# Filling VectorE's input ahead of GpSimd's, and taking two VectorE chunks ahead of GpSimd's first

## What was changed

On ScalarE, in all the places where the two fills of a stage follow each other, that of xk0 (VectorE's input) comes first and that of half1 (GpSimd's) second. On TensorE, a large stage of any period but the first takes VectorE's chunks 0 and 1, and then GpSimd's chunk 0, where it took GpSimd's chunk 0 and then VectorE's 0 and 1; the rest of the order stands.

```diff
-PE_ORDER_POOL_FIRST = [("g", 0), ("v", 0), ("v", 1), ("g", 1), ("v", 2), ("v", 3), ("both", 4)]
+PE_ORDER_VEC_FIRST = [("v", 0), ("v", 1), ("g", 0), ("v", 2), ("g", 1), ("v", 3), ("both", 4)]
...
             def period(w):
                 before = When(w.tc - 1, w.u)
-                fill_half1(w, 1)
                 fill_x0(w, 0)
                 fill_xk0(w, 1)
+                fill_half1(w, 1)
                 relu(before, 5)
...
                 fill_x0(w, 2)
+                fill_xk0(w, 3)
                 fill_half1(w, 3)
-                fill_xk0(w, 3)
                 fill_xk1(w, 3)
                 relu(w, 1)
...
             def rest(w):
                 relu(w, 2)
+                fill_xk0(w, 4)
                 fill_half1(w, 4)
-                fill_xk0(w, 4)
                 fill_xk1(w, 4)
                 relu(w, 3)
+                fill_xk0(w, 5)
                 fill_half1(w, 5)
-                fill_xk0(w, 5)
                 fill_xk1(w, 5)
                 relu(w, 4)
...
+            fill_xk0(end, 1)
             fill_half1(end, 1)
-            fill_xk0(end, 1)
...
-                order = ... PE_ORDER_POOL_FIRST if w.tc > 0 else ...
+                order = ... PE_ORDER_VEC_FIRST if w.tc > 0 else ...
```

More of the change, by code:

```diff
@@ L746, in stage @@
                 out = acc[acc_of(w, k)]
-                order = PE_ORDER0 if layer == 0 else PE_ORDER_POOL_FIRST if w.tc > 0 else PE_ORDER_FIRST if k == 3 else PE_ORDER
+                order = PE_ORDER0 if layer == 0 else PE_ORDER_VEC_FIRST if w.tc > 0 else PE_ORDER_FIRST if k == 3 else PE_ORDER
                 for pos, (who, c) in enumerate(order):
@@ L787, in last_stage @@
                 outs = [acc[acc_of(w, 1)][:, 0:BLK // 2], xk0[1][:, 0:BLK // 2]]
-                for pos, (who, c) in enumerate(PE_ORDER_POOL_FIRST):
+                for pos, (who, c) in enumerate(PE_ORDER_VEC_FIRST):
                     if who != "g":
@@ L803, in last_stage @@
                     for i, h in parts:
-                        first, end = pos == 0 and i == 0, pos == len(PE_ORDER_POOL_FIRST) - 1 and i == n - 1
+                        first, end = pos == 0 and i == 0, pos == len(PE_ORDER_VEC_FIRST) - 1 and i == n - 1
                         lo = BLK // 2 * h
```

## What the kernel has to compute

```python
x0 = embeddings                      # (2048, 32, 16)
xk = x0
for W in (W0, W1, W2):               # (32, 32, 64), (32, 64, 64), (32, 64, 64)
    xk = relu(einsum('bmd,bhd,mhk->bkd', x0, xk, W))
    outs.append(sum(xk, axis=2))
return concatenate(outs, axis=1)     # (2048, 192)
```

## Baseline

| what | before |
|---|---|
| time, median of 3 | 1019.42 us (1018.48 to 1019.57) |
| profiled execution: time, span | 1019.42 us, 1017.6 us |
| TensorE (PE) busy, granted clock | 1010.9 us (99%), 1.000 |
| VectorE (DVE) busy | 923.6 us (91%) |
| GpSimd (POOL) busy | 888.1 us (87%) |
| ScalarE (ACT) busy | 744.9 us (73%) |
| GpSimd idle before its products, for ScalarE's half1 | 105.7 us |
| VectorE idle before its products, for ScalarE's xk | 58.7 us |
| TensorE's share of the chain that ended last | 96% |

### Its profile

The page is one execution under the profiler, slowest core; times in us unless marked ns, Lnnn a source line. Parts: engine busy times, 40 slices in busy tenths (PEclk is TensorE's granted clock), DMA queues, the critical chain, the costliest instruction groups (busy, mean ns, idle before and its releaser), DMA issues.

```text
span 1017.6 us, 16305 instructions
## 1 busy us (share of the span) xinstructions
PE 1010.9 (99%) x4796; PEld 345.9 (34%) x4796; DVE 923.6 (91%) x524; ACT 744.9 (73%) x1256; POOL 888.1 (87%) x225
## 2 busy tenths in 40 slices
PE   9999999999999999999999999999999999999998
PEld 3333433333333333333333333333333333333334
DVE  6899998999989999899989989899898998999986
ACT  4777777777777768778687687786777767777772
POOL 5998979789797897978979788897989979899695
PEclk9999999999999999999999999999999999999999
DMA  9999394793938939298483975919669195792500
GB/s 221 233 230 228 82 226 103 165 222 77 232 80 186 211 87 230 59 205 191 110 188 81 227 169 129 232 37 227 147 153 223 43 228 125 173 203 66 125 0 8
DMA packets 66878, 156.75 MB, mean 154 GB/s; under 512 B 27776, under 2 KB 28160, under 8 KB 66816
## 3 DMA queue, kind: packets, MB, share of 16 engines
q1 hardware_dynamic: 65824, 154.72, 68.0%
q10 hardware_dynamic: 992, 1.44, 0.7%
HBM read 154.53 MB, written 1.57 MB: 153 GB/s over the span
## 4 chain that ended last, share of the span: by engine, by line
PE 96%; DMA 2%; SPq 2%; DVE 1%; issue 0%; ACT 0%
PE acc L772 67%; PE last_two L772 26%; DMA x0rot<-xt 2%; SPq L264 1%; PE acc L846 1%; PE xk L811 1%; PE acc L811 1%; DVE zv L479 0%; SPq L281 0%; SPq L257 0%; DVE sums L547 0%; SPq L287 0%; ACT act_sb L733 0%; DVE rows L449 0%; PE xk L846 0%
## 5 line engine op out<-in xcount | busy, mean ns | idle before, releaser
L404 POOL TENSOR_TENSOR zp<-x0rot,half 128x2048 f32<-128x2048 f32 x192 | 871.6, 4576 | 113.0 <-ACT half L599 105.7
L479 DVE TENSOR_TENSOR zv<-x0rot,xk 128x2048 f32<-128x2048 f32 x316 | 709.8, 2280 | 74.6 <-ACT xk L599 58.7
L772 PE MATMUL acc<-zv,w_sb 128*64 128x512 f32 x2120 | 552.3, 592 | 0.2 <-DVE zv L479 0.2
L772 PE MATMUL acc<-zp,w_sb 128*64 128x512 f32 x1128 | 347.0, 593 | 0.0
L599 ACT COPY half<-act_sb 32x512 f32<-32x512 f32 x504 | 310.6, 616 | 9.6 <-issue 2.4
L772 PEld LDWEIGHTS acc<-zv,w_sb 128*64 128x64 f32 x2120 | 178.5, 137 | 354.3 <-issue 335.8
L599 ACT COPY xk<-act_sb 32x512 f32<-32x512 f32 x504 | 292.6, 580 | 6.4
L772 PE MATMUL last_two<-zv,w_sb 128*64 128x512 f32 x880 | 224.8, 592 | 0.7 <-DVE zv L479 0.7
L479 DVE TENSOR_TENSOR zv<-x0rot,last_two 128x2048 f32<-128x2048 f32 x64 | 146.0, 2281 | 0.0
L772 PEld LDWEIGHTS acc<-zp,w_sb 128*64 128x64 f32 x1128 | 105.6, 137 | 107.8 <-issue 104.5
L772 PEld LDWEIGHTS last_two<-zv,w_sb 128*64 128x64 f32 x880 | 71.9, 137 | 144.5 <-issue 135.9
(11 more groups left out here) (54 smaller groups left out, 133.1 us busy)
## 6 DMA issues: line engine op xcount, KB each, us to landing
x0rot<-xt SPq DMA_DIRECT2D x374, 256.0 KB, 8.3
x0rot<-xt SPq DMA_DIRECT2D x256, 128.0 KB, 8.6
x0rep<-xt SPq DMA_DIRECT2D x124, 128.0 KB, 2.8
xj<-xt SPq DMA_DIRECT2D x64, 64.0 KB, 4.9
out<-rows SPq DMA_DIRECT2D x124, 12.0 KB, 8.5
w_sb<-w SPq DMA_DIRECT2D x2, 512.0 KB, 15.4
x0rep<-xt ACTq DMA_DIRECT2D x4, 128.0 KB, 3.9
x0rot<-xt ACTq DMA_DIRECT2D x2, 256.0 KB, 10.9
```

Source lines behind the costliest of these rows:

```text
L404: i = nc.gpsimd.tensor_tensor(zp[:, z % NZP].rearrange("p a c -> p (a c)").rearrange("p (a c) -> p a c", a=na), x0rot[:, slot, a0:a0 + na, ...
L479: i = nc.vector.tensor_tensor(zv[:, z % NZV].rearrange("p a c -> p (a c)").rearrange("p (a c) -> p a c", a=na), x0rot[:, slot, a:a + na, c ...
L772: last = [nc.tensor.matmul(out[K * blk:K * blk + K, :], lhsT, rhs[blk], start=first, stop=end) for blk in range(2)]
```

## Expected

The prediction took TensorE, busy 99% of the span, to bound the kernel. 8 odd periods at 4.1 us and 7 even ones at 2.4 gave about 50 us, taken as 43: 1062 us, range 1040 to 1080.

## On the chip

Change in run time: +4.7%.

The changed kernel takes 1066.87 us (median of 4 runs, 1066.47 to 1067.41) where the kernel before, in runs on the same chip, takes 1019.18 us: a ratio of 1.0469, 95% interval 1.0451 to 1.0487, or 47.7 us slower. The profiled execution has a span of 1065.6 us and a mean granted TensorE clock of 0.999.

The account below looks back on a forecast made before the run.

Parts of the forecast that it names:

- TensorE bounds the kernel: Whole kernel: TensorE is busy 99% of the span at full clock, so every microsecond a chunk comes late is paid in full.
- VectorE's second chunk: Odd periods, stages 1 and 3: made about 570.3 after the stored-part addition, wanted at 568.86; TensorE stalls about 1.5 us each.
- GpSimd's third chunk of stage 3: Stage 3: half1 is filled after xk0, so GpSimd's last chunk comes 3.6 us late in odd periods, 2 us in even.
- the prediction's rival: VectorE, with input about 5 us earlier, runs ahead and covers both waits: 1018 us; chance of within 0.2% was 0.03.
- The two waits: Odd period: VectorE's and GpSimd's late chunks lie on the same path and do not add; it loses some 3.7 us.
- 0.4 us a period in stages 4 and 5: Stages 4 and 5: the second fill and GpSimd's 13.6 us leave no slack, so 0.4 us a period is added.
- The sum of 50 us, cut to 43: Whole kernel: period losses give about 50 us; stalls giving the next stage's producers time take part back, leaving 43 us.

## Review

### Why the prediction was right

The change costs 47.7 us, 1066.87 us against 1019.18. The prediction said 1062 us, in a range of 1040 to 1080, and slower at 0.95.

**TensorE bounds the kernel, so a late chunk is paid in full: right.** TensorE had 6.7 us of idle time in the whole span, and its work is the same after. TensorE's share of the chain that ended last fell from 96% to 15%.

**VectorE's second chunk comes about 1.5 us late in stages 1 and 3 of odd periods, because it is made after the addition to the stored part and is now wanted one chunk earlier: right.** TensorE waits for VectorE 16 times, 23.7 us in total, two waits in each of eight odd periods. With TensorE's order changed alone the kernel takes 1052.40 us, stages 1 and 3 of its odd periods take 1.6 and 1.5 us more than before, and its new waits are all for VectorE.

**GpSimd's third chunk of stage 3 is late, because the fill of xk0 now stands ahead of half1's and must wait for VectorE's fourth chunk of stage 1: right in an odd period, too high in an even one.** ScalarE idles 4.96 us ahead of that fill in the odd period, and stages 0 to 3 of it take 3.8 us more, forecast 3.7. In the even period stage 3 takes 1.32 us more where 2.0 was forecast. There VectorE starts its three chunks 1.6 us ahead of stage 1 (527.36 for 528.97), where it was 0.9 us before (504.43 for 505.29), so the fourth chunk, for which the fill waits, comes earlier in the stage. Most of that lead does not need the earlier input of which the prediction's rival spoke: with TensorE's order changed alone and all fills as before it is 1.4 us (519.98 for 521.36). Whether it comes from the stalls of TensorE or from product buffers that come free sooner is not shown.

**The two waits lie on one path and do not add: right, and this is the main point of the outcome.** Putting back the fills of stage 3 alone gives 1054.34 us; asking for one VectorE chunk ahead of GpSimd's first, not two, gives 1073.23 us; both together give 1041.14 us. So 12.5 us are won by one, nothing by the other, and 25.7 by both. (The second kernel also lost about 6 us to a lower granted clock; its odd periods without such a fall take 66.14 to 66.17 us, the changed kernel's 66.02 to 66.17, so nothing is won there either.)

The main cause of the 47.7 us is thus a pair of waits side by side: stage 3 cannot end before GpSimd's third chunk, whose input ScalarE fills some 10 us later than before, nor before VectorE's second chunks of stages 1 and 3 have come. GpSimd's is the longer; when it is taken away, VectorE's still keeps an odd period at 65.4 us, where it was 66.1 with both and 61.8 before the change. In the changed kernel about 40 us of the loss stand in these stages: 3.79 us in each of eight odd periods and 1.32 in each of seven even ones, where GpSimd's chunk comes last. With the pair gone, the kernel is still 22 us slower than before, and TensorE waits for GpSimd only, most of all in stage 4; that the other changed fills cause these is read from the trace and not shown by a run.

**0.4 us a period in stages 4 and 5: right in size.** It is 0.56 us in the even period and 0.55 in the odd one, in both in stage 5; stage 4 takes 13.73 us as before.

**The sum of 50 us, cut to 43 because a stall gives the next producers time: the cut was the step that missed.** With the measured stages, 8 x (1.58 + 2.21 + 0.55) + 7 x (1.32 + 0.56) = 47.9 us, which is the 47.7 measured. Only the even periods gave something back, 0.7 us each, which is 5 us over seven, and the odd periods and the even stage 5 took about 3 us of that again. The reason given for the cut was general; no row had been read for it.

What the prediction did not say is that the halves of the change need each other. With the fills changed alone the kernel takes 1177.24 us: GpSimd's first chunk stands at the head of a stage and comes just as late, TensorE waits 109.6 us for it, and the granted clock falls after some of those waits (0.963 in the mean). The later place of that chunk in TensorE's order takes most of this back, at the price of VectorE's second chunk.

### What to carry to other kernels

When one engine fills the inputs of two others, the order of the fills is not only a question of which engine gets its input first: a fill that must wait for a buffer holds back all that stands behind it (here ScalarE stood idle for 4.96 us ahead of one), so put first the one whose buffer is free already. Before an order is changed on the engine that bounds the kernel, set for each chunk the time at which it is made beside the time at which it will be wanted; here two times, about 570.3 made and 568.86 wanted, foretold a wait of 1.4 us in an odd stage 1, which then took 1.6 us more. And when two waits end at the same place, take both away before either is called harmless.

### What the runs showed of the hardware

TensorE's granted clock fell in the middle of a kernel after quite short waits, and not after each of them. In the kernel with one VectorE chunk ahead of GpSimd's first, TensorE waits 2.03 to 2.74 us in stage 3 of each odd period. In five of the eight the clock then stood at 0.50 (1.2 GHz) for a while, beginning 0.2 to 1.3 us after the matmuls had started again, and a chunk of eight matmuls took up to 3.36 us, not 1.72; in the other three, after waits of 2.64 to 2.74 us, it stayed at 1.00. A fall made the period about 1.2 us longer, some 6 us in the whole kernel. In the kernel with the fills alone changed, with waits up to 3.4 us, the mean granted clock is 0.963. In the changed kernel itself, whose longest wait of TensorE for a product is 1.6 us, the mean is 0.999, and no such fall is in the records between the start and the end.
